# A macaron transformer layer on one core: q, k, v, attention, projection and routing merged into one straight-line stage

### What does this kernel compute?

```python
x = x + 0.5 * ffn(layernorm(x))
x = x + rwkv6(layernorm(x))
x = x + 0.5 * ffn(layernorm(x))

def ffn(x):                                   # H = 16 heads of 8, E = 8 experts, HID = 512
    q, k, v = split(_layernorm(x, ln1_w, ln1_b) @ w_qkv)
    attn = softmax(q @ k.T / sqrt(8))         # within a batch: 512 x 512 for each head
    x = x + (attn @ v) @ w_proj
    h = _layernorm(x, ln2_w, ln2_b)
    one_hot = one_hot_of(argmax(h @ gate_w + gate_b))
    return x + sum_e one_hot[:, e] * (gelu(h @ w1[e]) @ w2[e])
```

### Which lines change?

The three phases become one `mixer_phase` of straight code without loops or barriers inside. Batches 0 and 1 get q, k and v ahead of attention. After that, while attention works on batch b, batch b + 2 gets its norm, q, k and v, and batch b - 1 (its rank and scatter b - 2) is projected, normalised and routed; the pieces stand behind fixed units. The last batch's projection and routing stand behind the last unit. All PE results other than scores and attention's output share the ring of three PSUM banks. z of the first norm and the low parts of q and k of batches 2 to 7 move from DVE to POOL (ACT makes an additional full copy of q and k from PSUM for that), most double buffers become single, 1/sum goes from a POOL power to a DVE reciprocal, the transpose of the maxima comes one unit later, and the counting matmuls of the ranks take bf16 operands. The diff, cut to its core:

```diff
-def qkv_phase(nc, ps, s, x_all, z_all, v_all, qd, kd, load=None):
-def attention_phase(nc, ps, s, v_all, y_all, qd, kd, load=None):
-def project_phase(nc, ps, s, x_all, z_all, rows, expert, first_row, xs):
+def mixer_phase(nc, ps, s, x_all, z_all, rows, expert, first_row, xs, qd, kd, load=None):
...
+        def jobs(b, g, u):
+
+            here = []
+            if u == 1 and g % SHARE == 0 and (b or g):
+                here.append(("o", shared(b, g)))
+            if u == 1 and NG * b + g < LAST:
+                here.append(("m", NG * b + g + 1))
+            if b >= 2 and (g, u) == (0, 0):
+                here.append(("gate", b - 2))
+            if b >= 2 and (g, u) == (0, 2):
+                here.append(("rank", b - 2))
+            if b >= 1 and (g, u) == (1, 0):
+                here.append(("turn_y", b - 1))
+            if b + 2 < B and (g, u) == (1, 2):
+                here.append(("turn_z", b + 2))
+            if b >= 1 and (g, u) == (1, 3):
+                here.append(("project", b - 1))
+            if b + 2 < B and (g, u) == (2, 0):
+                here.append(("q", b + 2))
+            if b + 2 < B and (g, u) == (2, 2):
+                here.append(("k", b + 2))
+            if b >= 1 and (g, u) == (3, 0):
+                here.append(("turn_h", b - 1))
+            if b + 2 < B and (g, u) == (3, 2):
+                here.append(("v", b + 2))
+            if b == B - 1 and (g, u) == (3, 2):
+                here.append(("gate", b - 1))
+            if b == B - 1 and (g, u) == (3, 3):
+                here.append(("rank", b - 1))
+            return here
+
+        BEFORE = [("turn_z", 0), ("q", 0), ("k", 0), ("turn_z", 1), ("v", 0), ("q", 1), ("k", 1), ("v", 1)]
+        AFTER = [("o", NG * B // SHARE)] + [(k, B - 1) for k in ("turn_y", "project", "turn_h", "gate", "rank")]
...
             @block.tensor
-                bodies(pe, step)
+                for b, g in steps_in_order:
...
+                        for kind, j in jobs(b, g, u):
+                            job(kind, j)
...
             @block.scalar
+                def keep_query_key(k, j):
+                    act.wait_ge(made[k], j + 1)
+                    if j:
+                        act.wait_ge(stored[k], 16 * j)
+                    a.activation(parts[k][:, 0, :], ring(k, j), ACT.Copy).then_inc(high[k], 1)
+                    if j:
+                        act.wait_ge(low[k], j)
+                    a.activation(whole[k][:], ring(k, j), ACT.Copy).then_inc(full[k], 1)
...
             @block.vector
+                def invert(count):
+                    vec.wait_ge(o_copied, count)
+                    if count >= 2:
+                        vec.wait_ge(o_done, count - 1)
+                    v.reciprocal(inv[:].rearrange("p q h w -> p (q h w)"),
+                                 o_rows[:].rearrange("p q h w d -> p (q h w) d")[:, :, DK]).then_inc(inv_ready, 1)
...
+                for b, g in steps_in_order:
+                    G = NG * b + g
+                    for u in range(TPB):
+                        if G + 2 <= LAST:
+                            for pair in range(PAIRS):
+                                reduce_pair(G + 2, u, pair)
+                        if b >= 2 and (g, u) == (0, 0):
+                            choose(b - 2)
+                        if b + 2 < B and (g, u) == (0, 0):
+                            stats_of(b + 2, range(0, 2))
+                        if b + 2 < B and (g, u) == (0, 1):
+                            stats_of(b + 2, range(2, ST))
+                            moments_of(b + 2)
+                        if g % SHARE == 0 and u == 2 and G:
+                            invert(shared(b, g))
+                        if b >= 2 and (g, u) == (0, 2):
+                            places(b - 2)
+                        if b + 2 < B and (g, u) == (0, 3):
+                            norm_both(b + 2, range(0, 2))
+                        if b + 2 < B and (g, u) == (1, 0):
+                            norm_both(b + 2, range(2, ST))
+                        if b >= 1 and (g, u) == (1, 3):
+                            add(b - 1)
+                        if b >= 1 and (g, u) == (2, 0):
+                            done = row_stats(b - 1)
+                        if b >= 1 and (g, u) == (2, 1):
+                            row_moments(b - 1, done)
+                        if b >= 1 and (g, u) == (2, 2):
+                            halve(b - 1)
+                        if b >= 1 and (g, u) == (2, 3):
+                            norm_rows(b - 1)
...
+                invert(NG * B // SHARE)
+                add(B - 1)
+                row_moments(B - 1, row_stats(B - 1))
+                halve(B - 1)
+                norm_rows(B - 1)
+                choose(B - 1)
+                places(B - 1)
```

More of the change, by code:

```diff
@@ L234, in load_constants @@
     s["padding"] = padding
-    s["x_loaded"] = [ctx.semaphore("x_loaded0"), ctx.semaphore("x_loaded1")]
+    s["x_loaded"] = [ctx.semaphore(f"x_loaded{j}") for j in range(SL)]
+    s["routing_loaded"], s["routing_count"] = ctx.semaphore("routing_loaded"), 16 * len(routing)
     cast = ctx.semaphore("ident_cast")
@@ L272, in _ @@
                 sp.dma_start(dst[:], src).then_inc(loaded, 16)
-            for i in range(2):
-                here = slice(i * ST, (i + 1) * ST)
-                sp.dma_start(x_all[:, here, :], x_slices[:, here, :]).then_inc(s["x_loaded"][i], 16)
+            for j in range(SL):
+                here = slice(j * ST, (j + 1) * ST)
+                sp.dma_start(x_all[:, here, :], x_slices[:, here, :]).then_inc(s["x_loaded"][j], 16)
+            for dst, src in routing:
+                sp.dma_start(dst[:], src).then_inc(s["routing_loaded"], 16)
             sp.wait_ge(loaded, 16 * len(first))
@@ L471, in sem, with sbs @@
             return ctx.semaphore(name)
+        def sbs(name, shape, dt=F32):
+            return [sb(f"{name}{i}", shape, dt) for i in range(2)]
+        y_all = rows[:, :, 0:P]
+        c = s["counts"]
+        stats, moments = sb("stats", [P, ST, 6]), sbs("moments", [P, ST, 2])
+        spread, scales, power = sbs("spread", [P, 2, ST]), sbs("scales", [P, 2, ST]), sb("power", [P, 2, ST])
+        zn, hT = sb("zn", [P, ST, P]), sb("hT", [P, SW])
+        parts = {k: sb(k + "_parts", [P, SPLITS, SW], F32R) for k in "qk"}
+        whole = {k: sb(k + "_whole", [P, SW]) for k in "qk"}
+        v_all = sbs("v_all", [P, ST, H, DK + 1])
         PAIRS = GROUP // 2
@@ L476, in attention_phase @@
         vs = [sb(f"v_stack{i}", [P, TPB, GROUP, VW]) for i in range(NG)]
-        probs = [sb(f"probs{i}", [P, GROUP, T]) for i in range(2)]
-        maxima = [sb(f"maxima{i}", [P, 2, PAIRS, TPB]) for i in range(2)]
+        probs = sbs("probs", [P, GROUP, T])
+        maxima = sbs("maxima", [P, 2, PAIRS, TPB])
         NMAX = 2 * SPLITS * PAIRS * TPB
@@ L526, in half, with ring @@
+        PLACE = {user: i for i, user in enumerate(RING)}
+        assert len(PLACE) == len(RING)
+        def ring(*user):
+            return ps[:, FIRST_RING + PLACE[user] % RINGS, :]
         def half(h):
@@ L530, in score_rows, with tiles_in @@
             return slice(HALF * (h % 2), HALF * (h % 2) + MAXROW)
[L532 to L540 removed]
+        def tiles_in(j):
+            return slice(j * ST, (j + 1) * ST)
         with nc.Block() as block:
@@ L566, in step @@
-                def step(b, g, first, last):
-                    G = NG * b + g
-                    if not (last and g == NG - 1):
-                        place((g + 1) % NG, (g + 1) % 2, G + 2)
-                    if not last:
+                        at, count = HALF * e + MAXROW, SPLITS * PAIRS * TPB
+                        sp.dma_start(qs[G % NG][at:at + SPLITS, :, :].bitcast(F32),
+                                     max_rows[G % 2][e * count:(e + 1) * count, :].bitcast(F32)).then_inc(rows_placed, 16)
@@ new lines, in _ @@
+                store(0, "q", qd)
+                store(0, "k", kd)
+                for g in range(NG):
+                    load_group(0, g)
+                store(1, "q", qd)
+                store(1, "k", kd)
+                place(0)
+                for b, g in steps_in_order:
+                    G = NG * b + g
+                    if G < LAST:
+                        place(G + 1)
+                    if g == 3 and b + 2 < B:
+                        store(b + 2, "q", qd)
+                        store(b + 2, "k", kd)
+                    if b + 1 < B:
@@ L588, in _ @@
+                if load is not None:
+                    load[1](sp)
+                sp.wait_ge(pads_ready, 1)
+                for e in range(E):
+                    row = sp.value_load(pad_row[0:1, e:e + 1], min_val=0, max_val=E * (TOK + P) - P)
+                    sp.dma_start(xs[ds(row, P), :], s["padding"][:, 0, :]).then_inc(padded, 16)
+                sp.wait_ge(padded, 16 * E)
             @block.gpsimd
@@ new lines, in normalize @@
+                def normalize(count):
```

(209 more changed lines are left out.)

867 lines of the change are left out of this document (309 added, 558 removed).

### What did one profiled run look like?

How to read it: one execution, slowest core, us unless ns; L and a number is a source line. 1 busy time by engine, 2 the same in 40 slices (tenths; PEclk the granted TensorE clock), 3 DMA queues, 4 the chain that set the end, 5 groups by cost and what they waited for, 6 DMA issues and landing times. The chain is left out here.

```text
span 1515.8 us, 39418 instructions
## 1 busy us (share of the span) xinstructions
PE 1245.9 (82%) x12592; PEld 708.5 (47%) x12593; DVE 1065.5 (70%) x1896; ACT 851.6 (56%) x1710; POOL 646.5 (43%) x743
## 2 busy tenths in 40 slices
PE   5499999999969497398888746699999999875793
PEld 3234343434349497144454434233443434375793
DVE  8689989998645232468888757799899989264232
ACT  3178888888831253444334214288888888720451
POOL 4312343233336465355765632323432343337362
PEclk9689999999985699599999859599999999965897
DMA  5513342212001121100000005221212111001124
GB/s 177 164 30 78 100 108 60 63 47 55 16 1 34 56 69 45 49 2 3 3 3 2 3 1 224 55 58 46 56 44 57 43 56 44 2 8 61 49 68 122
DMA packets 81640, 81.93 MB, mean 54 GB/s; under 512 B 16265, under 2 KB 53868, under 8 KB 81536
## 3 DMA queue, kind: packets, MB, share of 16 engines
q1 hardware_dynamic: 72704, 70.01, 16.7%
q0 software_dynamic: 4608, 8.44, 1.7%
q10 hardware_dynamic: 4224, 2.10, 0.5%
HBM read 50.56 MB, written 29.93 MB: 53 GB/s over the span
## 5 line engine op out<-in xcount | busy, mean ns | idle before, releaser
L834 DVE TENSOR_REDUCE maxima<-ps 128x2 f32<-128x1024 f32 x512 | 623.9, 1225 | 73.9 <-PE ps L661 68.3
L816 ACT ACTIVATE probs<-ps 128x512 f32<-128x512 f32 x1024 | 552.8, 594 | 92.5 <-PE ps L688 76.2
L661 PE MATMUL ps<-k_stack,q_stack 62*128 62x512 f32 x1024 | 384.4, 474 | 35.2 <-DMA k_stack<-k_split 24.0
L688 PE MATMUL ps<-q_stack,k_stack 64*128 64x512 f32 x1024 | 385.0, 458 | 0.4
L699 PE MATMUL ps<-probs,v_stack 128*32 128x256 f32 x4096 | 329.3, 394 | 1.2 <-ACT probs L816 1.2
L661 PEld LDWEIGHTS ps<-k_stack,q_stack 62*128 62x128 f32 x1024 | 158.6, 194 | 232.8 <-DVE maxima L834 118.2
L621 POOL TENSOR_TENSOR inv<-o_rows,minus_one 128x32 f32<-128x32 f32 x32 | 174.1, 5439 | 132.4 <-ACT o_rows L797 132.4
L688 PEld LDWEIGHTS ps<-q_stack,k_stack 64*128 64x128 f32 x1024 | 160.3, 186 | 15.7 <-ACT probs L816 7.5
L699 PEld LDWEIGHTS ps<-probs,v_stack 128*32 128x32 f32 x4096 | 81.0, 108 | 169.7 <-issue 115.5
L613 POOL CAST neg_wide<-maxima 128x16 fp32r<-128x16 f32 x64 | 12.6, 196 | 302.1 <-DVE maxima L834 302.1
L1314 POOL DMA_INDIRECT expert_out<-yt,number x80 | 78.4, 979 | 69.4 <-POOL number L1310 35.0
(11 more groups left out here) (204 smaller groups left out, 1673.7 us busy)
## 6 DMA issues: line engine op xcount, KB each, us to landing
q_stack<-q_split SPq DMA_DIRECT2D x256, 64.0 KB
k_stack<-k_split SPq DMA_DIRECT2D x512, 32.0 KB
q_split<-q_parts SPq DMA_DIRECT2D x16, 512.0 KB, 2.7
k_split<-k_parts SPq DMA_DIRECT2D x16, 512.0 KB, 3.4
xt<-sorted SPq DMA_DIRECT2D x80, 64.5 KB
w<-in_L_ffn_w SPq DMA_DIRECT2D x16, 256.0 KB, 3.1
rows<-expert_out SPq DMA_DIRECT2D x16, 256.0 KB, 3.3
x_all<-in_L_attn_x SPq DMA_DIRECT2D x8, 256.0 KB, 3.0
```

The source lines that it names most:

```text
L661: mm = t.matmul(psS[:, h, :], qs[g][score_rows(h), h // 2, u * P:(u + 1) * P], ks[g][score_rows(h), h // 2, :], start=True, stop=True)
L688: t.matmul(ring("e", u, n), ks[g][half(h), h // 2, u * P:(u + 1) * P], qs[g][half(h), h // 2, :], start=True, stop=True).then_inc(e_ready, 1)
L816: a.activation(probs[u % 2][:, h, :], ring("e", u, n), ACT.Exp, scale=float(DK) ** -0.5).then_inc(e_read, 1)
L834: v.tensor_reduce(maxima[i][:, :, pair, u:u + 1], psS[:, 2 * pair:2 * pair + 2, :], AX_X, ALU.max, negate=True).then_inc(s_read, 1)
```

### What were the times without the change?

| | |
|---|---|
| time, median of 3 runs | 1516.36 us (1513.87 to 1516.38) |
| profiled execution, span | 1515.8 us |
| instructions | 39418 |
| PE busy | 1245.9 us, 82% |
| DVE busy | 1065.5 us, 70% |
| ACT busy | 851.6 us, 56% |
| POOL busy | 646.5 us, 43% |
| largest DVE group, maxima of scores (L834) | 623.9 us in 512 instructions |
| largest ACT group, exponentials (L816) | 552.8 us in 1024 instructions |
| POOL power for 1/sum (L621) | 174.1 us in 32 instructions |

### What was predicted before the run?

The prediction took PE (98.58% busy) and DVE (90.35%) as nearly full in attention. Per half, -32 at the start, -58 at the end and +62 inside attention give -28 us, both halves -56, so 1460 us, range 1405 to 1520.

### Faster or slower?

Faster: a run takes 2.8% less time than it did.

The changed kernel takes 1473.38 us (median of 4 runs, 1472.84 to 1476.75) against 1516.37 us: ratio 0.9717, 95% interval 0.9701 to 0.9734, 43 us less. The profiled execution went from 1515.8 to 1471.4 us, 44.4 us less.

The account below looks back on a forecast made before the run.

Parts of the forecast that it names:

- all stages around attention poorly filled: Stages before and after attention: claimed poorly filled, against PE busy 98.58% and DVE 90.35% inside attention.
- What bounds attention: Inside attention: PE (98.58%) and DVE (90.35%) nearly full; either binds in some groups, and ring banks wait for ACT.
- The start, 32 us a half: Before the first maxima: six slices fewer at 4.7 us save 28 us, the missing barrier a little; 32 us taken.
- The end, 58 us a half: After attention: the last batch's chain and four scatters end about 25 us after the last unit, saving 58 us.
- Inside attention, 62 us a half: Merged pieces of q, k, v and routing lengthen attention by 62 us, with bunching and waits above PE's floor.
- floor for PE: PE's least added time inside attention: 6 x 3.1 us for q, k, v plus 7 x 3.3 us for routing, 42 us.
- the 15 us that would have made the change a loss: Inside attention: pieces stall ring or score banks, a batch grows 15 us, not about 9; 1546 us; slower had chance 0.14.
- The sum: Whole kernel: start, end and attention terms give -28 us a half, -56 us for both, so 1460 us.

### Why was the prediction right, and where a term was off?

The forecast was 1460 us (1405 to 1520), and the kernel took 1473.4 us, against 1516.4 us before. The main cause of the 43 us is the overlap of routing. Before, 92 us passed between a half's last exponential and the first expert tile, with PE at half its clock for much of them (19.0 of 20 us busy at clock 0.50 between 460 and 480 us). With routing spread between attention's units 34 us pass, and attention grows by about 31 us for it. With routing merged and q, k and v left as they were, the kernel took 1470.4 us (0.9694 of before); with q, k and v merged and routing left as it was, 1516.2 us (1.0009). So all of the gain comes from one of the two merges, and the other gives nothing as it was built. The forecast called all stages around attention poorly filled; that holds for routing and not for q, k and v (DVE busy 19.86 of 20 us).

- **What bounds attention: partly right.** The forecast named PE (98.6% busy) and DVE (90%) as nearly full and let both count, with waits for ring banks. The runs bear that out, and ACT counts as much. The period of a batch was 43.2 us before and 52.2 us after. With the added matmuls issued twice PE was busy 6.0 us more in a batch, and the period was 58.0 us: 0.97 us for each us added. With DVE's added pieces doubled (DVE busy per batch up by 4.7 us, 46.4 to 51.1 us) it was 55.55 us where the clock stayed up, 0.7 us for each. With ACT's copies doubled (ACT busy up by 3.3 us) it was 55.25 us, 0.9 us for each. PE, DVE and ACT were 97%, 89% and 79% busy in a batch of the changed kernel, and none had room for more. In the timeline of PE its idle gaps stand behind the maxima, the normalised rows and the copies of q: 1.24 us in a batch of the changed kernel, 4.20 us with DVE's pieces doubled. That the few buffers between the engines (two pairs of score banks, three ring banks) pass the delays on is the likely reason; no run changed their number.
- **The start, 32 us a half: the term that was mis-sized.** The forecast had 28 us for six slices of q, k and v fewer, and 4 us for a barrier less. The first maxima came 21.9 us earlier in the first half (59.9 to 38.0 us). In the second, from the first statistics (at 899.6 and 883.3 us) to the first maxima, it was 29.4 us (54.3 to 24.9 us): the slices' 28 us and little for the barrier. In the first half the forecast also missed that the change puts six more slices of x and eight constants before the first barrier. SP, which issues the loads, takes 0.43 us or more for each, so DVE's statistics began at 13.01 instead of 5.68 us. With these loads moved behind the barrier they began at 5.72 us, the first maxima came 7.8 us sooner, and the ratio fell from 0.9717 to 0.9657.
- **The end, 58 us a half: right.** It was 58.2 and 57.3 us; the forecast let the last batch's scatters end about 25 us after the last unit, and they end 24 us after the start of the last exponential.
- **Inside attention, 62 us a half: right in size, partly by luck.** Attention grew by 59.5 and 57.8 us. The forecast's floor for PE was 42 us, from 3.1 us a batch for q, k, v and 3.3 us for routing. In the timeline of PE, from the start of a piece to the start of the next matmul behind it, the pieces take 3.8 us (0.59 transpose, 1.05 q, 1.06 k, 1.09 v) and 3.6 us (0.58, 1.09, 0.59, 0.99 and 0.31 for the transpose of y, projection, transpose of h, gate and, without the wait behind it, rank): 6 x 3.8 + 7 x 3.6 = 48 us. The other 10 to 11 us, where the forecast had 20, I put down to waits. So the forecast had the matmuls 6 us too low and the waits some 9 us too high, and the two errors nearly cancel. A batch grew by 9.0 us (43.2 to 52.2), as forecast, and not by the 15 us that would have made the change a loss.
- **The sum: 56 us forecast, 43 measured.** The traces have 44.4 us, 11.6 us less than forecast: 10.1 us from the first start, 6.8 us from the stretch between the first expert tile and the second half's maxima (2.6 us of them the start's term, and 4.2 us the expert stage and the recurrence, which took 388.1 instead of 383.8 us from the first expert tile to the second half's first statistics; the forecast put that at nothing, and its cause is open), 1.4 us from the ends and the last expert stage, less 6.7 us by which attention grew less than forecast.

Why did q, k and v give nothing? Their phase was well filled before: PE at full clock and DVE busy 19.86 of 20 us, 4.7 us a slice. Six slices moved into attention save some 28 us at the start of a half, and lengthen a batch of attention from 43.2 to 48.1 us, 29.4 us in all for the first half (343.8 to 373.2 us). A slice costs about as much inside (4.9 us) as outside (4.7 us). This zero also holds the late start: of the 1516.2 us some 7 us are the longer queue of first loads, so with these loads moved the merge of q, k and v alone might have given about 0.5%, an estimate from the 7.3 us above that was not run. Routing's phase was the opposite: latency, a half clock, and scatters behind it, 92 us for eight slices, against 4.6 us a batch inside (43.2 to 47.75 us). How much of the 92 us each of the three was, no run tells. The two costs inside add up (4.9 + 4.6 us against the measured 9.0 us), so the two merges hardly get in each other's way.

The Trainium skill says on the page "Perfetto Trace Analysis", section "Optimization Strategy", that a kernel whose most-contended engine changes over time may gain from interleaving its regimes. The trace agrees for routing (58 us off the end for 31 us inside) and not for q, k and v, whose regime was bound by DVE at 4.7 us a slice while attention had DVE at 90% as well.

The Trainium skill also calls, on the same page "Perfetto Trace Analysis", section "Identifying the Most-Contended Engine", the busy share of matmuls a poor measure of how near PE is to its peak. This case's traces agree in one respect: with ACT's copies doubled and PE's work the same, PE's busy time in a batch went from 50.8 to 53.1 us, so part of what the profile shows as busy is waiting.

What stays open: how much of the 9 us that a batch grew would go away with deeper buffers (all eight PSUM banks are in use, and it wasn't tried), and what the change's smaller parts gave by themselves. With q, k and v merged and routing left as it was, the ends still became 8.6 and 5.3 us shorter (91.9 to 83.3 us and 91.8 to 86.5 us), which must come from parts other than routing's overlap; 1/sum on DVE (0.35 instead of 5.44 us) is the likely one.

### What carries over to other kernels?

Before merging stages, ask of each stage on its own what it costs outside and inside: a stage that runs at full clock with an engine full has nothing to give to a stage that needs the same engine, and one that is latency, half clock and a long tail has all of it. Where three engines are at about 80% or more and few buffers lie between them, price each inserted piece at more than its PE time: here 7.4 us of matmuls with their DVE and ACT work lengthened a batch by 9.0 us, although DVE was only about 90% busy and ACT 80%. And look at what a restructuring puts in front of the first barrier.

### What did the runs show of the hardware?

- SP issued the small constant loads at 0.43 us each, and DVE's first work stood behind the barrier that follows them: eight more of them and six more loads of x (0.72 us each) were worth 7 us.
- In the kernel with DVE's pieces doubled, PE's clock fell to half for 3.4 to 6.9 us, three times in each half's attention. A batch with one dip of 3.4 us took 57.0 us instead of 55.55 us. Before one of the falls PE had been busy 4.47 of 6 us, with gaps of 1.05, 0.48 and 0.39 us behind DVE. Another fall had no such gaps before it: with the added matmuls doubled the clock fell for 3.4 us, at 172.8 us, after PE had been shown busy 12.00 of 12 us. In the changed kernel attention kept clock 1.00 from 70 us on in the first half and from 937 us on in the second, at 97 to 98% busy. The windows of the kernel with DVE's pieces doubled:

```profile
210.00:216.00 6.00, 4.47 (x41) 1.79 (x40) 6.00 (x12) 4.11 (x8) 2.50 (x5) 1.00 0.35 93
216.00:220.50 4.50, 4.11 (x25) 1.30 (x25) 2.89 (x3) 2.38 (x5) 0.00 (x0) 0.62 0.46 119
```

- POOL's power on 128x32 elements took 5.44 us; DVE's reciprocal of the same took 0.35 us.
